# Graph network kernel: 24 row fetches moved into the set-up, padding edges sorted last and two tiles left out of seven phases

## The edit

The node key of the padding slots becomes 50047, the largest key of the last group of 128, so that padding sorts behind every real edge, and tiles 98 and 99 (`USED` = 98) hold padding alone. Seven edge phases (enter, the two layers, join, reverse's edge pairs, gru and filter) go over 98 tiles. What the other phases read of the two tiles is set to zero: the state, the message and reverse rows, and the degree banks.

The ring of buffer pairs grows from 10 to 12. The key tile is filled, and its two loads are issued, ahead of the weight loads in the set-up, and GpSimd issues the 24 fetches of the first 12 tiles there, ahead of its part in the set-up (`tensor_scalar` and the `pow` at L255). The order phase fetches tiles 12 to 99. Its SyncE program issues the weight load, the ten attribute transfers and then the stores, as before, and waits for the attributes in one semaphore.

```diff
 TILES = 100
 SLOTS = TILES * P
-PAD_NODE = N_NODES
+PAD_NODE = -(-N_NODES // P) * P - 1
 EDGE_ROWS = N_EDGES // TILES
 LANES = 5
 ROUNDS = TILES // LANES
...
-PAIRS = 10
+PAIRS = 12
+EARLY = PAIRS
+USED = -(-N_EDGES // P)
+turns_of = lambda l, lanes=LANES: len(range(l, USED, lanes))
...
-        elif not isinstance(j, int) or j + 1 < n:
+        elif not isinstance(j, int) or j + 1 < n + (l < extra):
             mine[stage](l, j + 1)
 
     def one(j, now=lanes, before=lanes):
...
         @block.sync
         def _(sp):
+            sp.wait_ge(keys_set, 1)
+            for k, name in ((BY_DST, "dst"), (BY_SRC, "src")):
+                sp.dma_start(e.keys[0:EDGE_ROWS, k, :], a[name].rearrange("(p t) -> p t", t=TILES)).then_inc(keys_loaded, 16)
             for out, src in loads:
                 sp.dma_start(out, src).then_inc(loaded, 16)
             sp.wait_ge(vec, 22)
@@ -242,6 +249,7 @@
 
         @block.gpsimd
         def _(pool):
+            pool.memset(e.keys[:, :, :], PAD_NODE).then_inc(keys_set, 1)
             pool.memset(c.ident[:, :], 0.0).then_inc(zeroed, 1)
             pool.memset(c.ones3[:, :], 1.0).then_inc(ones_set, 1)
             pool.wait_ge(zeroed, 1)
@@ -249,10 +257,15 @@
                                base=0, pattern=[[-1, P]], channel_multiplier=1).then_inc(ident_made, 1)
 
             pool.memset(c.power[:, :], -0.5).then_inc(zeroed, 1)
+            pool.wait_ge(keys_loaded, 32)
+            for t in range(EARLY):
+                for side, k in enumerate((BY_SRC, BY_DST)):
+                    gather(pool, e.ends[:, t, side, :], a["x"], e.keys[0:EDGE_ROWS, k, t:t + 1], c.bound[N_NODES - 1]).then_inc(early_fetched, 16)
             pool.wait_ge(loaded, 16 * len(loads))
             pool.tensor_scalar(scale[:, :], rows[:, VAR, :], BN_EPS, None, ALU.add).then_inc(zeroed, 1)
             pool.wait_ge(zeroed, 3)
             pool.tensor_tensor(rstd[:, :], scale[:, :], c.power[:, :], ALU.pow).then_inc(rstd_made, 1)
+            pool.wait_ge(early_fetched, 32 * EARLY)
...
-        ends = w.one("ends", [EDGE_ROWS, PAIRS, 2, D])
-        fetched, packed, attributes_packed = ([w.sem(f"{n}{i}") for i in range(PAIRS)] for n in ("fetched", "packed", "attributes"))
+        fetched, packed = ([w.sem(f"{n}{i}") for i in range(PAIRS)] for n in ("fetched", "packed"))
+        attributes_packed = w.sem("attributes_packed")
         packed_rows = d["packed"].rearrange("(p t) c -> p t c", t=TILES)
 
         with nc.Block() as block:
             @block.sync
             def _(sp):
-                sp.wait_ge(made, 8)
-                for k, name in ((BY_DST, "dst"), (BY_SRC, "src")):
-                    sp.dma_start(keys[0:EDGE_ROWS, k, :], a[name].rearrange("(p t) -> p t", t=TILES)).then_inc(loaded, 16)
+                sp.wait_ge(made, 7)
                 sp.dma_start(weight[0:EDGE_ROWS, :], a["edge_weight"].rearrange("(p t) -> p t", t=TILES)).then_inc(loaded, 16)
-                for i in range(PAIRS):
-                    rows = slice(i * (N_EDGES // PAIRS), (i + 1) * (N_EDGES // PAIRS))
-                    sp.dma_start(d["packed"][rows, 2 * D:3 * D], a["edge_attr_128"][rows]).then_inc(attributes_packed[i], 16)
+                for i in range(10):
+                    rows = slice(i * (N_EDGES // 10), (i + 1) * (N_EDGES // 10))
+                    sp.dma_start(d["packed"][rows, 2 * D:3 * D], a["edge_attr_128"][rows]).then_inc(attributes_packed, 16)
                 for t in range(TILES):
                     i, n = t % PAIRS, t // PAIRS
-                    sp.wait_ge(fetched[i], 32 * (n + 1))
+                    if n:
+                        sp.wait_ge(fetched[i], 32 * n)
                     sp.dma_start(packed_rows[:, t, 0:2 * D], ends[:, i, :, :].rearrange("p u d -> p (u d)")).then_inc(packed[i], 16)
                 for i in range(PAIRS):
-                    sp.wait_ge(attributes_packed[i], 16)
-                    sp.wait_ge(packed[i], 16 * TILES // PAIRS)
+                    sp.wait_ge(packed[i], 16 * len(range(i, TILES, PAIRS)))
+                sp.wait_ge(attributes_packed, 160)
                 sp.wait_ge(table_step, 9)
                 sp.dma_start(d["starts"].rearrange("(p h) k -> p h k", p=P), starts[:, :, :]).then_inc(table_stored, 16)
                 sp.wait_ge(table_stored, 16)
 
             @block.gpsimd
             def _(pool):
-                pool.memset(keys[:, :, :], PAD_NODE).then_inc(made, 1)
                 pool.memset(weight[:, :], 0.0).then_inc(made, 1)
                 pool.memset(zero[:, :], 0.0).then_inc(made, 1)
                 pool.memset(zerob[:, :], 0.0).then_inc(made, 1)
@@ -736,20 +747,18 @@
                           allow_small_or_imprecise_dtypes=True).then_inc(made, 1)
                 pool.iota(edge[:, :], pattern=[[1, TILES]], base=0, channel_multiplier=TILES,
                           allow_small_or_imprecise_dtypes=True).then_inc(made, 1)
-                pool.wait_ge(made, 7)
+                pool.wait_ge(made, 6)
                 pool.affine_select(out=earlier[:, :], in_=earlier[:, :], compare_op=ALU.is_gt, fill=0.0,
                                    base=0, pattern=[[1, P]], channel_multiplier=-1).then_inc(made, 1)
-                pool.wait_ge(loaded, 48)
-                for t in range(TILES):
+                for t in range(EARLY, TILES):
                     i, n = t % PAIRS, t // PAIRS
-                    if n:
-                        pool.wait_ge(packed[i], 16 * n)
+                    pool.wait_ge(packed[i], 16 * n)
                     for side, k in enumerate((BY_SRC, BY_DST)):
                         gather(pool, ends[:, i, side, :], a["x"], keys[0:EDGE_ROWS, k, t:t + 1], c.bound[N_NODES - 1]).then_inc(fetched[i], 16)
...
+                for name in ("message", "reverse"):
+                    for t in range(USED, TILES):
+                        sp.dma_start(d[name][t * P:(t + 1) * P], zeros[:, :]).then_inc(unused_zeroed, 16)
...
+                pool.memset(c.state[:, USED:TILES, :, :], 0.0)
...
-                rounds(pool, STAGES, {"load": load}, ROUNDS, unrolled=True)
+                rounds(pool, STAGES, {"load": load}, USED // LANES, unrolled=True, extra=USED % LANES)
...
+                for k in range(2):
+                    v.memset(g.bank[k][:, USED * HITS:TILES * HITS], 0.0)
...
-                rounds(pool, STAGES, {"load": load}, TILES // DEEP, DEEP, unrolled=True)
+                rounds(pool, STAGES, {"load": load}, USED // DEEP, DEEP, unrolled=True, extra=USED % DEEP)
...
-EDGE_PAIRS = TILES // 2
+EDGE_PAIRS = USED // 2
...
-    n_rounds = TILES // FEW
+    n_rounds, more = USED // FEW, USED % FEW
...
-        phase_setup(nc, c, a)
         with ExitStack() as order:
             e = allocate_order(nc, order)
-            phase_order(nc, c, a, d, e)
+            with ExitStack() as both_ends:
+                e.ends = both_ends.enter_context(nc.sbuf_tensor("ends", [EDGE_ROWS, PAIRS, 2, D], F32))
+                phase_setup(nc, c, a, e)
+                phase_order(nc, c, a, d, e)
```

More of the change, by code:

```diff
@@ L167, in allocate, with phase_setup @@
     return c
-def phase_setup(nc, c, a):
+def phase_setup(nc, c, a, e):
     with ExitStack() as ctx:
@@ L192, in phase_setup @@
         loaded = sem("loaded")
+        keys_set, keys_loaded, early_fetched = sem("end_keys_set"), sem("end_keys_loaded"), sem("early_fetched")
         zeroed = sem("zeroed")
@@ L670, in phase_order @@
         w = Work(nc, ctx, "order", FEW)
-        keys = w.one("keys", [P, 2, TILES], I32)
+        keys, ends = e.keys, e.ends
         parts = w.one("parts", [P, 2, 2, TILES], I32)
@@ L751, in _ @@
             def _(dve):
-                dve.wait_ge(loaded, 48)
+                dve.wait_ge(loaded, 16)
                 flat = keys[:, :, :]
@@ L832, in _ @@
             def _(pe):
-                pe.wait_ge(made, 8)
+                pe.wait_ge(made, 7)
                 for k in range(2):
@@ L943, in allocate_order @@
     e = Chip()
+    e.keys = ctx.enter_context(nc.sbuf_tensor("keys", [P, 2, TILES], I32))
     e.entry = ctx.enter_context(nc.sbuf_tensor("entry", [P, 2, TILES], I32))
@@ L980, in phase_keys @@
         begins, first, away = w.one("begins", [TILES, 2], I32), w.one("first", [TILES, 1]), w.one("away", [TILES, 1])
+        unused_zeroed = w.sem("unused_zeroed")
         begins_loaded, begins_judged = w.sem("begins_loaded"), w.sem("begins_judged")
@@ L1001, in _ @@
                 sp.wait_ge(stored, 64 + 32 * PARTS)
+                sp.wait_ge(unused_zeroed, 32 * (TILES - USED))
             @block.gpsimd
@@ L1639, in store @@
                     sp.dma_start(tile_rows(d["message"], AT(l, j)), message[l][:, :]).then_inc(stored[l], 16)
-                rounds(sp, STAGES, {"keys": load, "keep": keep, "store": store}, ROUNDS)
+                rounds(sp, STAGES, {"keys": load, "keep": keep, "store": store}, USED // LANES, extra=USED % LANES)
                 for l in range(LANES):
-                    sp.wait_ge(stored[l], 16 * ROUNDS)
```

(56 more changed lines are left out.)

## The program it belongs to

```python
h = relu(layernorm(x))
x = x + sage(h)                # 3 layers: (segment_sum(h[src], dst) / deg) @ Wl.T + bl + h @ Wr.T
h = relu(layernorm(x))
x = x + gru(h, edge_weight)    # weighted means over both directions into GRU gates
h = relu(layernorm(x))
x = x + gated(h, edge_attr_128)  # sigmoid(e @ Wg + bg) * (e @ Wf + bf) * hidden[dst], mean over src
h = relu(layernorm(x))
x = x + segment_sum(h[src], dst) @ Wn.T + bn + h @ Ws.T + bs
```

## The kernel as it stood

| what | value |
|---|---|
| median of 3 runs | 4336.8 us (4334.44 to 4338.79) |
| the profiled execution | 4335.24 us, its span 4333.6 us |
| busy: TensorE, VectorE, ScalarE, GpSimd | 74%, 65%, 56%, 63% |
| mean granted TensorE clock | 0.812 of full speed |
| VectorE reads `layer_near` in layer 1, first to last start (100 tiles) | 1994.9 to 2139.9 us |
| the same in layer 2 | 2236.8 to 2401.2 us |
| ScalarE writes `join_message`, first to last start (100 tiles) | 2503.5 to 2664.7 us |
| VectorE writes `edges_f` in reverse, first to last start (50 pairs) | 2762.2 to 2898.4 us |
| ScalarE writes `rev_sums` in reverse, first to last start | 2767.4 to 2899.6 us |

### Its profile

The page is one execution under the profiler, slowest core; times in us unless marked ns, Lnnn a source line. Parts: engine busy times, 40 slices in busy tenths (PEclk is TensorE's granted clock), DMA queues, the critical chain, the costliest instruction groups (busy, mean ns, idle before and its releaser), DMA issues. The chain is left out here.

```text
span 4333.6 us, 73131 instructions
## 1 busy us (share of the span) xinstructions
PE 3225.8 (74%) x14725; PEld 2051.4 (47%) x14725; DVE 2822.2 (65%) x13568; ACT 2406.4 (56%) x6759; POOL 2713.1 (63%) x2628
## 2 busy tenths in 40 slices
PE   4992999999999975765757502669999994477752
PEld 2551566666666644554545402445555553233332
DVE  4991888888888856754547586326666662276742
ACT  2661999999999965652423387235666662122210
POOL 4886888888888843414426063456666665677756
PEclk8995999999999986777978756789999995555555
DMA  3332111111111127767879686663333333333332
GB/s 103 88 82 74 31 50 45 44 44 49 44 44 48 46 36 186 221 179 115 120 155 163 186 115 163 184 164 72 80 78 80 80 75 102 99 93 92 93 109 70
DMA packets 598213, 422.69 MB, mean 98 GB/s; under 512 B 143828, under 2 KB 546055, under 8 KB 598022
## 3 DMA queue, kind: packets, MB, share of 16 engines
q1 hardware_dynamic: 471478, 284.57, 23.1%
q0 software_dynamic: 73744, 110.04, 16.4%
q10 hardware_dynamic: 52800, 26.22, 2.1%
HBM read 243.67 MB, written 185.31 MB: 99 GB/s over the span
## 5 line engine op out<-in xcount | busy, mean ns | idle before, releaser
L1555 ACT ACTIVATE dense_h<-dense_x,dense_shift,dense_rstd 125x128 f32<-125x128 f32 x1600 | 657.9, 489 | 110.0 <-DVE dense_shift L1542 110.0
L1533 POOL TENSOR_TENSOR dense_rstd<-dense_mv,power 125x4 f32<-125x4 f32 x400 | 420.5, 1053 | 137.2 <-DVE dense_mv L1529 134.4
L639 POOL DMA_INDIRECT layer_near<-into,rec_by_dst x200 | 201.1, 1005 | 308.9 <-POOLq L65 216.1
L1523 DVE BATCH_NORM_STATS2 dense_stats<-dense_x 125x6 f32<-125x128 f32 x1600 | 348.7, 280 | 12.7 <-DMA dense_x<-x 2.4
L639 POOL DMA_INDIRECT gru_out<-from,rec_by_dst x200 | 207.2, 1036 | 178.2 <-PE gru_right L1585 154.7
L639 POOL DMA_INDIRECT order_ends<-x,order_keys x200 | 255.2, 1276 | 69.0 <-issue 60.4
L410 PE MATMUL dense_bank<-ident,dense_h 125*128 125x125 f32 x1600 | 228.6, 274 | 90.8 <-ACT dense_h L1555 89.1
L410 PEld LDWEIGHTS dense_bank<-ident,dense_h 125*128 125x128 f32 x1600 | 188.0, 143 | 150.6 <-ACT dense_h L1555 100.2
L639 POOL DMA_INDIRECT dense_near<-starts,entry x200 | 229.1, 1146 | 47.9 <-issue 44.4
L639 POOL DMA_INDIRECT filter_near<-from,rec_by_dst x200 | 208.2, 1041 | 64.1 <-issue 60.7
L447 PE MATMUL dense_bank<-dense_gT,whhT 128*128 128x500 f32 x400 | 212.3, 613 | 13.8 <-ACT dense_r L511 6.7
(11 more groups left out here) (395 smaller groups left out, 10450.4 us busy)
## 6 DMA issues: line engine op xcount, KB each, us to landing
into<-sums ACTq DMA_DIRECT2D x100, 256.0 KB
dense_x<-x SPq DMA_DIRECT2D x100, 224.0 KB
out<-dense_y SPq DMA_DIRECT2D x100, 224.0 KB
sum_msg<-message SPq DMA_DIRECT2D x75, 256.0 KB
kept<-enter_x SPq DMA_DIRECT2D x100, 128.0 KB
message<-layer_message SPq DMA_DIRECT2D x200, 64.0 KB, 6.6
layer_x<-kept SPq DMA_DIRECT2D x100, 128.0 KB
kept<-gru_own SPq DMA_DIRECT2D x100, 128.0 KB
```

The source lines that it names most:

```text
L639: return pool.indirect_dma_start(out=out, out_offset=None, in_=table, in_offset=bass.IndirectOffsetOnAxis(ap=index, axis=0), bounds_check= ...
L1523: last = v.bn_stats(self.stats[l][:, i, 0:6], src[:, i, :])
L1533: return pool.tensor_tensor(self.rstd[l][:, :], self.mv[l][:, :, 1], c.power[0:self.p, 0:self.u], ALU.pow)
L1555: last = self.nc.scalar.activation(out[l][:, i, :], src[:, i, :], ACT.Relu, bias=self.shift[l][:, i:i + 1], scale=self.rstd[l][:, i:i + 1])
```

## On the chip

The kernel now needs 0.79% less time.

The changed kernel takes 4303.9 us (median of 4 runs, 4298.24 to 4308.03), beside 4337.8 us for the kernel before, run beside it: a ratio of 0.9921, with a 95% interval of 0.9906 to 0.9935. That is 34 us less, and inside the range. The profiled execution took 4303.75 us, its span 4302.1 us at the same mean granted clock of 0.812.

What follows compares the result with a forecast made beforehand. GpSimd's fetches were taken to set the order phase's end, and steady tile cadence the edge phases' gain. 4336.8 us plus 7 for set-up and order, minus 35 for two tiles, gave about 4309 us, range 4292 to 4327.

Steps and rivals of the forecast that it cites:

- Two tiles at the steady cadence: Edge phases: two tiles of a hundred go at 17.6 us a tile summed over six phases, saving 35 us.
- Layer 2 and reverse: Edge phases: layer 2 saves two tiles at 1.66 us each; reverse counts nothing, its sums over all 100 tiles ending beside it.
- The sum: Whole kernel: 4336.8 us plus 7 for set-up and order minus 35 for the edge phases, about 4309 us.
- a longer set-up: Set-up: early fetches end near 43 us, so the pow starts at 44 instead of 28.25, moving what follows about 16 us.
- a ring refilled no earlier: Order phase: stores stand behind attribute transfers starting 16 us later, so the 25th fetch comes near 120 us instead of 111.7.
- a little quicker: Order phase: attribute transfers speed up a little without fetches beside them; set-up and order together get about 7 us longer.
- The way to the other side: Dense or gru: TensorE's clock below 0.812 eats the 28 us, ending near 4348 us; slower by over 0.2% had chance 0.04.

## Review

### Why the prediction was right

**The whole.** Forecast were 4309 us, 28 us less than before; measured were 4303.9 us, 34 us less. The main cause of the gain is that seven edge phases go over 98 tiles instead of 100, and nothing else in the change makes a gain that can be measured: with all 100 tiles again, but the padding sorted last and the fetches early, the kernel took 4346.0 us beside 4344.1 us for the kernel before (ratio 1.0004, interval 0.9991 to 1.0018); with the 98 tiles and the padding behind them, but the fetches put back into the order phase, it took 4303.8 us beside 4344.1 us (0.9914, interval 0.9894 to 0.9934).

**Two tiles at the steady cadence.** The step said: take each phase's span from its first to its last tile, divide by 99, and count two tiles, together 35 us. The table has the spans in us, as means of the profiles: two kernels with 100 tiles (the one before and the one with all tiles again) and four with 98: the changed one, one with the early fetches put back into the order phase, one with the first 12 stores of fetched rows ahead of the transfers of `edge_attr_128`, and one with 8 of the 24 early fetches behind the pow.

| phase | 100 tiles | 98 tiles | less | forecast |
|---|---|---|---|---|
| enter | 232.0 | 227.1 | 4.9 | 4.7 |
| layer 1 | 144.4 | 141.5 | 2.9 | 2.9 |
| layer 2 | 165.2 | 164.5 | 0.7 | 3.3 |
| join | 161.6 | 157.4 | 4.2 | 3.3 |
| reverse (edge pairs) | 134.6 | 130.1 | 4.5 | 0 |
| gru | 651.2 | 638.0 | 13.2 | 13.2 |
| filter | 391.5 | 383.4 | 8.1 | 7.9 |

gru's span was 651.2 us in both kernels with 100 tiles and 638.0 us in all four with 98; that term is exact. TensorE's matmuls fill that phase: by the profile of the kernel before they were busy for all of the 500 us from 3000 us on. Enter, join and filter agree within a microsecond, in means of spans that differ by up to 4.4 us from kernel to kernel.

**Layer 2 and reverse.** Layer 2 was to give 3.3 us and gave 0.7: its span was 164.4 and 165.9 us with 100 tiles and 164.0 to 164.8 us with 98. Here are two stretches in the middle of it. The columns are the stretch and its length, busy time and instructions of TensorE's matmuls, its weight loads, VectorE, ScalarE and GpSimd, then the granted clock, the DMA engines' share and GB/s; first the kernel before, then the changed one:

```profile
2285.00:2310.00 25.00, 18.22 (x97) 14.12 (x97) 19.70 (x68) 9.44 (x33) 16.95 (x17) 0.96 1.01 162
2310.00:2335.00 25.00, 19.92 (x103) 15.88 (x101) 18.64 (x63) 9.26 (x33) 15.38 (x16) 0.90 1.00 171
```

```profile
2287.00:2312.00 25.00, 18.32 (x89) 14.60 (x90) 18.75 (x64) 8.61 (x30) 15.12 (x16) 0.87 1.02 163
2312.00:2337.00 25.00, 18.44 (x90) 14.84 (x90) 17.11 (x59) 8.46 (x30) 14.43 (x15) 0.86 1.01 153
```

The DMA share is 1.0 in both, and the rate is 162 and 171 GB/s before and 163 and 153 after. It would be easy to say that layer 2 gains nothing because its transfers set the pace. But in layer 1, where the span fell by the 2.9 us that were forecast, the share is as high, again before and then changed:

```profile
2019.90:2044.90 25.00, 18.91 (x92) 15.29 (x93) 13.94 (x50) 8.73 (x30) 19.19 (x20) 0.87 1.02 84
```

```profile
2026.10:2051.10 25.00, 18.54 (x99) 14.84 (x100) 14.30 (x51) 9.27 (x32) 19.21 (x20) 0.93 1.02 86
```

So a share of 1.0 goes with both outcomes, and why layer 2 gave so little stays open.

Reverse was put at nothing, because its sums over all 100 tiles end beside the edge pairs. The span of its pairs is 4.5 us shorter with 49 pairs. The sums, which end last, took 132.2 and 128.9 us in the two kernels with all pairs and 126.3 to 130.0 us in the other four, on average 2.2 us less. These ranges overlap, so the runs do not settle whether nothing was right.

**The sum.** Without reverse the spans of the table fall by 34.0 us, and with it by 36.2 (its sums) to 38.5 (its pairs). Up to the dense phase 2.8 us are lost, and in it 3.4 us more that nobody forecast. That makes 30.0 to 32.3 us, an estimate from these spans, beside 31.5 between the two profiled spans. Gru and filter, 21 us of the 35, came out as said. That the whole came within 6 us of the forecast is in part luck, since layer 2 and the dense phase missed one way and the stretch up to the dense phase the other.

**The early fetches bring nothing.** The step said: 24 fetches leave GpSimd's part of the order phase, 38 us, and both a longer set-up and a ring refilled no earlier take it back, with 7 us more to pay. The mechanism was right and the size 4 us too high: the dense phase starts at 403.0 us instead of 400.2, 2.8 us later. The pow starts at 42.80 us (44 was said). The 25th fetch starts at 114.12 us, where 120 was said. The mis-sized term is the transfers of `edge_attr_128`, behind which the stores stand: without fetches beside them their issue took 27.0 us instead of 31.2, where "a little quicker" was said, and they started 13.6 us later, not 16. GpSimd stands idle for 34.6 us before that fetch.

With the first 12 stores issued ahead of those transfers the 25th fetch starts at 83.58 us, the dense phase starts 29.6 us earlier, and the kernel takes 4281.9 us beside 4344.1 (ratio 0.9870, interval 0.9850 to 0.9889, against 0.9921 for the changed kernel). That shows that the order in which SyncE issues its transfers limits what fetching early can bring: 27.0 of the 30.5 us by which that fetch moved are the issue of the ten transfers.

The pow's place does not give that time back. With 16 of the 24 fetches ahead of the pow and 8 behind it, the pow started 9.8 us earlier, but the set-up ended only 2.1 us earlier, since the last fetches then ended it, and the kernel took 4304.7 us (ratio 0.9920), the time of the changed one.

The Trainium skill, DMA: Bandwidth & Descriptors, section "Queues, rings and completion order", states that each DMA engine consumes the descriptors of a ring in ring order. By that a store also waits behind what the transfers ahead of it have left in the ring. The traces agree, in the small part that is not issue: a store behind the ten transfers had landed 7.2 us after its issue, the first store with them behind it after 3.7 us.

**The way to the other side** was a lower granted clock of TensorE in dense or gru, which would have eaten the gain. It did not come: the mean is 0.812 in both profiles and gru's span is that of its tiles. Dense itself, from its first load to its last output on VectorE, took 1214.3 us instead of 1210.9. With the fetches put back and with the 12 stores first it was 1210.8 us, with all tiles again 1213.5, with 8 fetches behind the pow 1214.1. Its code is the same in all of them; these 3 us stay unexplained.

### What to carry to other kernels

Work moved ahead of a phase is only worth what it lets start earlier: follow the buffer it fills to whoever empties it, and look at what that engine issues first. Here 38 us of fetches moved and the next fetch started 2.5 us later, until the stores were put ahead of the bulk transfers. Leaving out padded tiles, which takes sorting the padding to the end, gave their steady cadence, span over tiles, within a microsecond in five of these phases, and to the tenth in gru, where TensorE is always busy. It did not in layer 2, and a DMA share of 1.0 did not tell the two apart, so a high share is no proof that the transfers set the pace.

### What the runs showed of the hardware

A fetch of GpSimd of 125 rows with indices from SBUF takes 1.27 us to issue in the median, 1.58 us from one to the next, and keeps that pace in the set-up beside the weight loads and in the order phase beside VectorE's work. It did not in the set-up of the kernel with eight fetches behind the pow. There three fetches took 1.94, 2.86 and 2.85 us, and each ended 0.4 us after the end of one of VectorE's casts of one partition by 1792 elements from f32 to bf16 (1.07 to 1.08 us each). The casts were no longer than in the changed kernel, where no fetch runs beside them. They are not the whole cause: at 1.27 us the two longest fetches would have ended at 59.33 and 62.50 us, before their casts began at 59.48 and 62.64. Ahead of each of these two casts ran a subtraction of two such rows (2.01 us), so that it seems to have a part in it; how large a part is not measured.

The Trainium skill, SBUF — State Buffer, section "Who interferes with whom", states that copies, casts and `tensor_scalar` of VectorE can enter modes that take a pair of SBUF ports shared with GpSimd, and that whichever of the two engines issues second then waits. Long fetches beside casts of the usual length agree with a wait on GpSimd's side; which mode the casts ran in no run here shows.
